# Three expert stages put into hardware loops, and a list's scatter moved one block later on GpSimd

### What does this kernel compute?

```python
x = x + _L0_gnn_ref(_layernorm(x), ...)       # two graph convolutions
x = x + _L0_ffn_ref(_layernorm(x), ...)       # GAT scores over edges, then 4 experts, gated by the top 2
x = x + _L1_gnn_ref(_layernorm(x), ...)       # HGT attention; weights chosen by node_type_4, 4 kinds
x = x + _L1_ffn_ref(_layernorm(x), ...)       # soft MoE: 8 experts on every node
...
x = x + _L2_ffn_ref(_layernorm(x), ...)       # switch MoE: 8 experts, each on its own rows
x = x + _L3_gnn_ref(_layernorm(x), edge_weight, ...)   # weighted sum over edges
x = x + _L3_ffn_ref(_layernorm(x), ...)       # shared MoE: the same 2 experts for every node

# _L1_ffn_ref, for each expert e
h = relu(bn(x @ W1[e] + b1[e]));  h = relu(bn(h @ W2[e] + b2[e]))
y += (h @ Wo[e] + bo[e]) * w[e]
```

### What does the change do?

Python's `range` becomes `Fori`, a loop that the engine runs: over the experts in pairs (all engines of `expert_mlps`, when there are more than two experts; TensorE and ScalarE of `switch_experts`), and over the five rounds of an expert (TensorE, ScalarE and VectorE of `expert_mlps`). Addresses and semaphore values that held a constant then come from registers. `order.write` moves from the block of the edge sums to the front of the next one, ahead of the sort's columns in GpSimd's program, and `AT_FIRST` falls from 82 to 72, so that 10 columns move from there to the soft MoE.

```diff
-AT_FIRST = 82
+AT_FIRST = 72
...
@@ -1833,7 +1833,7 @@
             else:
-                for i in range(experts // 2):
+                with eng.Fori(0, experts // 2) as i:
                     for q in range(2):
                         body(i, q)
...
@@ -1864,7 +1864,7 @@
                         wait_alone(pe, loaded[q], (i + 1) * 16 * (len(mids) + 1))
-                    for j in range(ROUNDS):
+                    with pe.Fori(0, ROUNDS) as j:
                         r = (i * 2 + q) * ROUNDS + j
...
@@ -1900,7 +1900,7 @@
-                    for j in range(ROUNDS):
+                    with act.Fori(0, ROUNDS) as j:
...
@@ -1923,7 +1923,7 @@
-                    for j in range(ROUNDS):
+                    with dve.Fori(0, ROUNDS) as j:
...
-def edge_softmax_sums(nc, kit, nm, at, scores, top3, acc, space, loads, expert, beside):
+def edge_softmax_sums(nc, kit, nm, at, scores, top3, acc, space, loads, expert):
...
         with nc.Block() as block:
-            block.gpsimd(beside)
-
             @block.sync
...
-def gat_moe_stage(nc, kit, A, x, bufs, own, beside_sums, beside):
+def gat_moe_stage(nc, kit, A, x, bufs, own, beside):
...
@@ -4318,7 +4316,7 @@
             def pairs(eng, body):
-                for i in range(E // 2):
+                with eng.Fori(0, E // 2) as i:
                     for q in range(2):
                         body(i, q, i * 2 + q)
...
-                def send_more(pool):
+                def send_and_order(pool):
+                    order.write(pool)
                     back_sort.send(pool, 42, AT_FIRST, pace)
-                gat_moe_stage(nc, kit, A, x, bufs, own, order.write, send_more)
+                gat_moe_stage(nc, kit, A, x, bufs, own, send_and_order)
```

More of the change, by code:

```diff
@@ L3079, in gat_moe_stage @@
                     (to, what(AHEAD + 1).rearrange("o (k p) f -> p (o k) f", p=P))
-                    for to, what in ((w1_first, of("L0_ffn_W1")), (w2_first, of("L0_ffn_W2")))], expert, beside_sums)
+                    for to, what in ((w1_first, of("L0_ffn_W1")), (w2_first, of("L0_ffn_W2")))], expert)
             with ExitStack() as c3:
```

### Where does the old version spend its time?

One profiled execution on the slowest core, in us unless ns is written; L12 is line 12 of the kernel. 1 busy time (PEld: TensorE's weight loads), 2 busy tenths in 40 slices (PEclk: granted clock), 3 DMA queues, 4 the chain that ended last, 5 costly groups with the idle time before them and its releaser, 6 DMA issues. The chain is left out here.

```text
span 5824.4 us, 76642 instructions
## 1 busy us (share of the span) xinstructions
PE 4455.4 (76%) x22956; PEld 3160.5 (54%) x22992; DVE 3382.3 (58%) x7272; ACT 1667.1 (29%) x3841; POOL 2404.3 (41%) x2718
## 2 busy tenths in 40 slices
PE   5876987858868695777588899989997593555567
PEld 1213444646646453555366777778986362455456
DVE  8988983556667556999486444431014135555544
ACT  0873662512223351111002333332232122000022
POOL 0753007827733335776000388802210301677600
PEclk8998998969989897888599899999998796777779
DMA  1001447612263389999373100033432321333300
GB/s 32 2 12 66 187 186 226 222 39 56 55 78 101 129 331 320 337 337 315 126 244 114 27 13 19 7 108 108 127 103 82 105 87 35 109 101 101 90 19 22
DMA packets 413474, 695.81 MB, mean 119 GB/s; under 512 B 117355, under 2 KB 301554, under 8 KB 408458
## 3 DMA queue, kind: packets, MB, share of 16 engines
q1 hardware_dynamic: 316578, 439.97, 24.0%
q0 software_dynamic: 96320, 250.79, 14.0%
q10 hardware_dynamic: 192, 0.15, 0.0%
HBM read 450.43 MB, written 239.64 MB: 118 GB/s over the span
## 5 line engine op out<-in xcount | busy, mean ns | idle before, releaser
L1095 POOL DMA_INDIRECT wsum_a_rows<-table,edge_src x416 | 424.4, 1020 | 214.3 <-issue 119.4
L1109 PE MATMUL wsum_a_ps<-wsum_a_hot,wsum_a_rows 128*128 128x128 f32 x1664 | 312.1, 364 | 255.8 <-DMA wsum_a_rows<-table,edge_src 255.8
L2224 POOL DMA_INDIRECT big<-hgt_table,edge_key x416 | 397.6, 956 | 156.1 <-issue 145.9
L1109 PEld LDWEIGHTS wsum_a_ps<-wsum_a_hot,wsum_a_rows 128*128 128x128 f32 x1664 | 288.3, 270 | 279.6 <-DMA wsum_a_rows<-table,edge_src 279.6
L3910 PE MATMUL sagel_ps<-sagel_piece,sagel_high 128*128 128x448 f32 x1050 | 397.6, 379 | 0.8 <-issue 0.8
L3910 PE MATMUL sagel_ps<-sagel_piece,sagel_low 128*128 128x448 f32 x1050 | 383.9, 366 | 0.0
L2274 PE MATMUL hgt_s_pq<-big 128*128 x1248 | 224.4, 339 | 154.6 <-DVE hgt_s_tmp L2317 121.0
L790 PE MATMUL cnt_ps<-cnt_hot_s,cnt_hot_d 128*128 128x512 bf16 (+1 forms) x1724 | 310.8, 334 | 39.2 <-DVE cnt_hot_s L772 35.6
L557 POOL DMA_INDIRECT back_sorted<-back_space_too x309 | 305.9, 990 | 58.2 <-issue 51.1
L3854 POOL CAST sagel_piece<-x 128x1792 fp32r<-128x1792 f16 (+1 forms) x75 | 112.8, 1504 | 517.0 <-PE sagel_ps L3910 410.4
L2224 POOL DMA_INDIRECT big<-gat_table,own_src x288 | 273.6, 950 | 90.7 <-issue 81.1
(11 more groups left out here) (1009 smaller groups left out, 10983.9 us busy)
## 6 DMA issues: line engine op xcount, KB each, us to landing
hgt_edge_values<-big SPq DMA_DIRECT2D x104, 512.0 KB, 5.5
big<-hgt_edge_values SPq DMA_DIRECT2D x104, 512.0 KB, 4.3
x<-counts SPq DMA_DIRECT2D x75, 448.0 KB, 3.2
x<-counts SPq DMA_DIRECT2D x75, 336.0 KB, 2.9
counts<-big SPq DMA_DIRECT2D x25, 832.0 KB, 3.4
counts<-big SPq DMA_DIRECT2D x25, 768.0 KB, 3.3
big<-counts SPq DMA_DIRECT2D x30, 640.0 KB
counts_turned<-big SPq DMA_DIRECT2D x30, 640.0 KB
```

Source lines behind the costliest of these rows:

```text
L1095: nc.gpsimd.indirect_dma_start(rows[n % DEEP][:, u, :], None, table, bass.IndirectOffsetOnAxis(ap=e.src[:, g:g + 1], axis=0)).then_inc(gat ...
L1109: mm = nc.tensor.matmul(ps[r.slot % 2][u][:, k * P:(k + 1) * P], rows[r.slot][:, u, k * P:(k + 1) * P], hot[r.slot % 2][:, u, :], start=Tr ...
L2224: nc.gpsimd.indirect_dma_start(rows[n % DEEP][:, u, :], None, at.table, bass.IndirectOffsetOnAxis(ap=at.index[:, g:g + 1], axis=0)).then_i ...
```

### How fast was the old version?

| | |
|---|---|
| time, median of 3 | 5830.79 us (5827.71 to 5836.62) |
| profiled execution, its own time | 5827.71 us |
| span of the profile | 5824.4 us, 76642 instructions |
| TensorE matmul busy | 4455.4 us (76%) |
| VectorE busy | 3382.3 us (58%) |
| ScalarE busy | 1667.1 us (29%) |
| GpSimd busy | 2404.3 us (41%) |
| granted TensorE clock, mean | 0.874 |
| instruction queue q8 | 213 packets, 3.49 MB |

### What did the forecast say?

The end was taken as set by stages in series, priced block by block: 5831 + 37 (GpSimd last in the last GAT-MoE block) + 8 (loops, 50 rounds) = 5876 us, range 5852 to 5925.

### Did it help?

Slower: a run takes 0.55% more time than it did.

The changed kernel takes 5871.68 us (median of 4 runs, 5863.23 to 5875.25) against 5833.50 us for the kernel before beside it. The ratio is 1.0055, with a 95% interval of 1.0043 to 1.0067: it is slower by half a percent. The size is less certain than these four runs say: over all 21 executions of the changed kernel on record the median is 5864.66 us (5855.42 to 5875.25), and over the 29 of the kernel before that ran beside the experiments it is 5834.79 us. So the change costs between 30 and 38 us; the two profiled executions are 37 us apart.

What follows compares the result with a forecast made beforehand.

Steps and rivals of the forecast that it cites:

- unlikely case: Ending not slower: list's waits (38 us) nearly vanish, edge-sum block shortens; about 5830 us; chances 0.04 faster, 0.05 within 0.2%.
- feared case: Expert rounds: VectorE or ScalarE, with registers in every address, falls behind TensorE; 1 us a round makes the loops 50 us.

### Why was the prediction right in the time and partly wrong in its parts?

The time, 5871.7 us, lies 4 us under the 5876 that was forecast (11 us under by the median of all 21 executions). That it came so close is luck: terms of the sum were off in opposite directions.

**Main cause: GpSimd becomes the last engine of the last GAT-MoE block.** The prediction said that writing the list (80 us, free in the block before) would stand ahead of 30 columns of the sort, 137 us in all, and hold the HGT stage back by 37 us. The mechanism is shown. The experiments shared a small addition to how some wait values are worked out, which alone left the time at 5833.93 us (5834.79 for the kernel before beside it). With the move and its 10 columns fewer, and no loops, the kernel took 5855.98 us against that 5833.93, and VectorE sat idle 35 us at the end of the block, against 0.3. With 56 in place of 72 columns sent by the end of that block (loops and list as in the changed kernel), the time fell to 5842.10 us, 23 to 30 under the changed kernel, and VectorE's idle time there from 29 to 11 us. The size was high: in the changed kernel GpSimd's program lasts 124 us, not 137. The list took 73 us and the columns 1.70 us each, not 80 and 1.89. In the other direction the sum left out the end of GpSimd's program: GpSimd's drain there is done 4.7 us after its last memset, while the HGT stage began 0.3 us after VectorE's last instruction before the change. 37 - 13 + 5 = 29, and the block is 28.6 us longer.

The list's 73 us are no gift of the move. The prediction allowed for a shorter writing in the later block; in six profiles it took 80, 81 and 74 us beside the edge sums and 73, 79 and 81 beside the last experts. With the move alone, where it took 79, the block grew by 34 us.

**The ten columns moved to the soft MoE are free.** This held. They make the sends end at about 3819 of 3856.5 us. With 26 columns more than before instead of 10 the soft stage was no longer either, 533.8 us against 533.9.

**A term was missing: the block that the list left gets shorter.** The prediction called the list free there, since GpSimd was idle. GpSimd's time was free, the DMA engines' wasn't: VectorE waited 17.5 us for the edges' ends in that block with the list beside it, and 2.8 us without. All six profiles part this way: 16.4 to 19.7 us in the three with the list there, 2.7 or 2.8 in the three without. The block went from 171.7 to 162.6 us, and from 174.4 to 162.3 when the move was made alone. The prediction named this only as part of its unlikely case. So the move costs 19.5 us by the stages of the changed kernel, 22.1 when it was made alone, and not 37.

*DMA: Bandwidth & Descriptors* of the Trainium skill, under "Specifications", says that transfers below 512 B make a DMA engine read, modify and write. The trace agrees that small pieces are dear: the list moves one number at a time (14 KB landed 17.6 us after its issue in the kernel before), and in 40 us beside its columns the engines were 95% busy at 112 GB/s, against 27% at 86 GB/s without it. No run here separates the read-modify-write from other costs of a small piece.

**The loops were sized at half, and in the wrong place.** The prediction spread 8 us over 50 rounds, 0.15 us each, as an estimate without a row. The loops alone took 5850.25 us against 5833.93, 16.3 us, of which the three expert stages show 12.9; the other 3.4 us are less than what untouched parts differ by between profiles (the start up to the edge-sum block took 1664.3 to 1676.0 us). Per round they cost nothing: TensorE's rounds follow each other every 12.93 us with no gap, as in the kernel before, so the jump and the register work stay hidden behind its matmuls. The price shows where TensorE drains, at handovers between engines and at the end of a stage:
- At each change of expert TensorE drains before it releases the weights. Its gap there was 0.26 us and became 0.7, or 1.2 where the outer loop jumps back too: 6.4 us in the soft MoE, from 1.8.
- In the switch MoE, which the prediction left out, TensorE and ScalarE take turns at two points. Each of its 8 experts has two such handovers, 0.73 and 0.84 us before, 0.80 and 0.99 after, besides the change of expert (0.26 us before, 0.84 with the outer jump and 0.37 without after). The stage is 5 us longer.
- At the end of a stage VectorE is the last one, and its chain is longer: 0.35 us of waiting is new between adding the bias and adding to `x`. SAGE's first step comes 6.2 us after the start of the last soft matmul, 3.9 before.

Here are such handovers in the switch MoE, before and then after, in TensorE's timeline; the first row of each is a change of expert, in the kernel after one with the outer jump:

```profile
4610.14 1.07 PE L4350 MATMUL swx_ps<-ident,big 128*128 128x128 f32 x8 [0.26 <-issue]
4611.94 14.00 PE L4358 MATMUL swx_ps<-big 128*128 128x512 f32 x32 [0.73 <-ACT big L4378]
4626.77 14.08 PE L4365 MATMUL swx_py<-big 128*128 128x256 f32 x64 [0.84 <-ACT big L4381]
```
```profile
4679.17 1.09 PE L4348 MATMUL swx_ps<-ident,big 128*128 128x128 f32 x8 [0.84 <-issue]
4681.07 13.99 PE L4356 MATMUL swx_ps<-big 128*128 128x512 f32 x32 [0.81 <-ACT big L4376]
4696.05 14.08 PE L4363 MATMUL swx_py<-big 128*128 128x256 f32 x64 [0.99 <-ACT big L4379]
```

*Advanced Engine Details and Errata* of the Trainium skill, under "Control Flow Timing", puts a compare-and-branch at about 108 ns. The trace has about 0.45 us more at a change of expert with the outer jump than at one without, so by an estimate from that page's figure the branch alone would be a quarter of it; no run here splits the rest.

**The feared case didn't come.** The prediction allowed for VectorE or ScalarE falling behind TensorE through registers in every address, at 1 us a round. VectorE does lose 0.35 us on each answer, but still waits for TensorE in each soft round, 248 us in all (314 before). In the shared MoE ScalarE loads its function table in every round of the first expert, five times 1.28 us instead of once, because the load now stands inside the loop; TensorE shows no gap there.

In sum: forecast 37 + 8 = 45 us over the 5831 us of before; shown by the runs that made each part alone, 22 + 16 = 38 us over 5834, while the whole change measured 30 to 38. The term that was too large and the ones too small or missing nearly met by luck.

### What carries over to other kernels?

Side work that is free by its engine's idle time can still cost through the DMA engines, and when it is moved, both blocks have to be summed: the one that it leaves and the one that it joins. In a kernel of blocks, add up the side engine's whole program for a block, its drain included, and compare it with the block's length. What is past it goes one for one into the time: here GpSimd ended 7.4, 24.1 and 30.2 us after VectorE in three kernels, and the block grew by 10.6, 28.6 and 34.4 us, 3 to 5 us more each time for the drain. The remedy is to move pieces to a block with room. The hardware loops here cost TensorE nothing where matmuls were queued across the jump; count the price of a loop at drains, at handovers between engines and at the end of a stage.

### What did the runs show of the hardware that was not expected?

- 25 scatters of one number per partition and a fill of 14 KB nearly tripled the landing time of the 512 KB loads beside them, from 4.4 to 12.7 us.
- The same list took 73 to 81 us for the same work, in either block. Much of that is how long its own DMAs took: the wait behind its 25 scatters was 6.6, 9.2, 9.7, 14.0, 15.3 and 15.7 us in six profiles.
- GpSimd's drain at the end of a block was done 3.4, 4.7 and 4.8 us after its last memset in the three kernels where it ended the block, and the next block waited for it.
- A maximum with zero in the working of 931 wait values (440 of them on VectorE, 94% busy in its stage) added no instruction, 76642 in both profiles, and nothing that can be measured: ratio 1.0002.
